# Attention in unrolled steps of two score tiles, with the keys' low part as two matmuls of 64 rows

## What was changed

Attention is unrolled into 32 units k of two score tiles (pair t = k // 4, batch, head; step u = k % 4 in the pair). A unit's two tiles share a PSUM twin of two banks; its maximum, its reciprocal and its copy of the transposed tiles are one instruction each. The two score twins alternate, and the transposed tiles have one twin; the context and the queries have a bank each, shared with the folds. For the second half of a batch's queries the high parts stand in rows 64 to 127 and the low parts in rows 0 to 63 of Q. K_lo is now multiplied with the high parts of the queries alone, in 64 rows: rows 0 to 63 for the first tile, rows 64 to 127 for the second. Q is double buffered, its splits are by halves (four instructions for two), raw weights have three slots (the first of them in the space of the expert weights, which are therefore loaded later), the folds are made up to two pairs ahead, `fold_f` is one matmul with a block-diagonal operand, and `project` is distributed anew in the last pair and behind it.

```diff
-        bank = [stack.enter_context(nc.psum_tensor(f"bank{i}", [P, 512], F32)) for i in range(8)]
+        twin = [stack.enter_context(nc.psum_tensor(f"twin{i}", [P, 2 * L], F32)) for i in range(4)]
+        bank = [twin[i // 2][:, i % 2 * L:(i % 2 + 1) * L] for i in range(8)]
...
-        A_hi = sb("A_hi", [P, NC, P], F32R)
-        A_lo = sb("A_lo", [P, NC, P], F32R)
+        A_hi = [sb(f"A_hi{i}", [P, NC, P], F32R) for i in range(SLOTS)]
+        A_lo = [sb(f"A_lo{i}", [P, NC, P], F32R) for i in range(SLOTS)]
...
-        Q = [sb(f"Q{h}", [P, TOK], F32R) for h in range(2)]
+        Q = [[sb(f"Q{i}{h}", [P, TOK], F32R) for h in range(2)] for i in range(2)]
         nmax = sb("nmax", [P, TILES])
         rsum = sb("rsum", [P, TILES])
         rinv = sb("rinv", [P, TILES])
-        prob = [sb(f"prob{i}", [P, L]) for i in range(4)]
+        prob = [sb(f"prob{i}", [P, NS, L]) for i in range(PROBS)]
         probT = [[sb(f"probT{b}{h}", [P, NL, S]) for h in range(2)] for b in range(B)]
...
+        def fold_bank(f):
+            return CTX_BANK if f < EARLY else Q_BANK
+        def score_pair(k):
+            return twin[k % 2][:, :].rearrange("p (c l) -> p c l", c=NS)
+        def halves(a, sc, at=None):
+            at = sc * DC if at is None else at
+            return a[at:at + DC, :].rearrange("p (b c n) -> p b c n", b=B, c=NS)[:, :, sc, :]
...
+            def exponentials(k):
+                act.wait_ge(s["max_made"], k + 1)
+                if k >= PROBS:
+                    act.wait_ge(s["transposed"], k - PROBS + 1)
+                for sc in range(NS):
+                    i = NS * (k % (TILES // NS)) + sc
+                    nc.scalar.activation(prob[k % PROBS][:, sc, :], score_pair(k)[:, sc, :], ACT.Exp,
+                                         bias=nmax[:, i:i + 1], accum_out=rsum[:, i:i + 1]).then_inc(s["exp_made"], 1)
+            def copy_probT(k):
+                t, b, h = unit_of(k)
+                act.wait_ge(s["transposed"], k + 1)
...
+            for k in range(ALL):
+                t, u = k // UNITS, k % UNITS
+                if k == 0:
+                    fold_hi(1)
+                if u == 1 and t:
+                    copy_ctx(t - 1, 0)
+                    if t < HP - 1:
+                        copy_B(t - 1)
+                    else:
+                        copy_B(HP - 2)
+                        copy_B(HP - 1)
+                if u == 2 and t + 1 < HP:
+                    q_hi(t + 1, 0)
+                    q_hi(t + 1, 1)
+                if u == 3 and t:
+                    copy_ctx(t - 1, 1)
+                exponentials(k)
+                if k == 3:
+                    fold_hi(2)
+                if u == 0 and EARLY <= t + 1 < HP:
+                    fold_hi(t + 1)
+                if k == UNITS + 2:
+                    act.wait_ge(s["small_loaded"], 48)
+                    copy(gate_hl[:, :, 0, :], gate_raw[:, :, :], "gate_hi")
+                    nc.scalar.activation(gain[:, :], gain_raw[:, :], ACT.Tanh).then_inc(s["gain_done"], 1)
+                if k >= 2:
+                    copy_probT(k - 2)
...
             def q_lo(t, h):
-                hold("q_hi", 2 * t + h + 1)
-                v.tensor_tensor(Q[h][DC:P, :], bank[5][DC * h:DC * h + DC, :], Q[h][0:DC, :].bitcast(F32),
-                                ALU.subtract).then_inc(s["q_lo"], 1)
+                hold("q_hi", NS * (2 * t + h + 1))
+                for sc in range(NS):
+                    v.tensor_tensor(halves(Q[t % 2][h], sc, DC - sc * DC), halves(bank[Q_BANK], sc, DC * h),
+                                    halves(Q[t % 2][h], sc).bitcast(F32), ALU.subtract).then_inc(s["q_lo"], 1)
...
+            def row_max(k):
+                hold("scored", k + 1)
+                v.tensor_reduce(nmax[:, at_unit(k)], score_pair(k), AX, ALU.max, negate=True).then_inc(s["max_made"], 1)
+            def normalise(k):
+                hold("exp_made", NS * (k + 1))
+                v.reciprocal(rinv[:, at_unit(k)], rsum[:, at_unit(k)]).then_inc(s["inv_made"], 1)
+                hold("inv_made", k + 1)
+                for sc in range(NS):
+                    i = NS * (k % (TILES // NS)) + sc
+                    v.tensor_scalar(prob[k % PROBS][:, sc, :], prob[k % PROBS][:, sc, :], rinv[:, i:i + 1], None,
+                                    ALU.mult).then_inc(s["normalised"], 1)
+            for k in range(ALL):
+                t, u = k // UNITS, k % UNITS
+                ahead = u == 3 and EARLY <= t + 2 < HP
+                if ahead:
+                    copy_rT(t + 2)
+                if k == 2:
+                    copy_rT(2)
+                row_max(k)
+                if k == 0:
+                    fold_lo(1)
+                if k == 2:
+                    copy_F(2)
+                if ahead:
+                    copy_F(t + 2)
+                if u == 1 and t:
+                    ctx_split_lo(t - 1, 0)
+                    if t < HP - 1:
+                        B_split_lo(t - 1)
+                    else:
+                        B_split_lo(HP - 2)
+                        B_split_lo(HP - 1)
+                if u == 2 and t + 1 < HP:
+                    q_lo(t + 1, 0)
+                    q_lo(t + 1, 1)
+                if u == 3 and t:
+                    ctx_split_lo(t - 1, 1)
+                if k:
+                    normalise(k - 1)
+                if k == 3:
+                    fold_lo(2)
+                if u == 0 and EARLY <= t + 1 < HP:
+                    fold_lo(t + 1)
+            normalise(ALL - 1)
...
+            def scores(k):
+                t, b, h = unit_of(k)
+                if k >= 2:
+                    hold("exp_made", NS * (k - 1))
+                if t == 0:
+                    hold("k_lo", b + 1)
+                if b == 0:
+                    hold("q_lo", NQ * t + NQ // 2 * (h + 1))
+                for sc in range(NS):
+                    mm(score_pair(k)[:, sc, :], Q[t % 2][h][:, rows_at(b, sc)], K_hi[:, b, :], start=True, stop=False)
+                for sc in range(NS):
+                    part = slice(sc * DC, sc * DC + DC)
+                    last = mm(score_pair(k)[:, sc, :], Q[t % 2][h][part, rows_at(b, sc)], K_lo[part, b, :], start=False,
+                              stop=True)
+                last.then_inc(s["scored"], 1)
+            def transposes(k):
+                if k == 0:
+                    hold("k_lo", B)
+                else:
+                    hold("probT_copied", k)
+                for sc in range(NS):
+                    hold("normalised", NS * k + sc + 1)
+                    for c in range(NL):
+                        at = c * S + sc * P
+                        last = nc.tensor.transpose(twin[2][:, at:at + P], prob[k % PROBS][:, sc, c * P:(c + 1) * P],
+                                                   ident)
+                last.then_inc(s["transposed"], 1)
+            def attend(t, b):
+                hold("probT_copied", t * UNITS + 2 * (b + 1))
+                if t + b:
+                    hold("ctx_lo", t * B + b)
+                else:
+                    hold("A_lo_made", EARLY)
+                for c in range(NL):
+                    for h in range(2):
+                        last = mm(bank[CTX_BANK][DC * h:DC * h + DC, 0:S], kv[:, b * NL + c, 0, :],
+                                  probT[b][h][:, c, :], start=(c == 0), stop=(c == NL - 1))
+                last.then_inc(s["attended"], 1)
...
-                mm(bank[i % 2][:, :], Q[h][:, rows], K_hi[:, b, :], start=True, stop=False)
-                mm(bank[i % 2][:, :], Q[h][:, rows], K_lo[:, b, :], start=False, stop=True).then_inc(s["scored"], 1)
...
+            for k in range(ALL):
+                t, u = k // UNITS, k % UNITS
+                scores(k)
+                if k == 0:
+                    fold_a(1)
+                if k == 1:
+                    fold_r(2)
+                if k == 2:
+                    fold_f(2)
+                if k == 3:
+                    fold_a(2)
+                if u == 3 and EARLY <= t + 2 < HP:
+                    fold_f(t + 2)
+                if u == 0 and EARLY <= t + 1 < HP:
+                    fold_a(t + 1)
+                if k >= 2:
+                    transposes(k - 2)
+                if u == 0 and t:
+                    attend(t - 1, 0)
+                    if t < HP - 1:
+                        fold_b(t - 1)
+                    else:
+                        fold_b(HP - 2)
+                        fold_b(HP - 1)
+                if u == 1 and t + 1 < HP:
+                    queries(t + 1)
+                if u == 2 and t:
+                    attend(t - 1, 1)
+                if u == 2 and EARLY <= t + 2 < HP:
+                    fold_r(t + 2)
+                if t == HP - 1 and u == 1:
+                    project(0, range(HP - 2))
+                if t == HP - 1 and u == 3:
+                    project(1, range(HP - 2))
+            project(0, (HP - 2,))
+            project(1, (HP - 2,))
```

(183 more changed lines are left out.)

204 lines of the change are left out of this document (100 added, 104 removed).

## The program it belongs to

```python
# attention, on layernorm(x); H = 16 heads, b = 2, s = 256, l = 512, d = 64
q_hk = (hidden_q @ Wq.T).reshape(b, s, H, K)
q_big = einsum('bshk,hkq->bshq', q_hk, w_kc_q)
kv_rope = kv_c * cos[None] + _rotate_half(kv_c) * sin[None]
q_r = einsum('bshq,hqr->bhsr', q_big, W_qr)
k_r = einsum('bld,hdr->bhlr', kv_rope, W_kr)
attn = softmax(einsum('bhsr,bhlr->bhsl', q_r, k_r))
ctx_c = einsum('bhsl,bld->bhsd', attn, kv_rope)
ctx_lat = einsum('bhsd,hkd->bshk', ctx_c, w_kc_kv)
out = ctx_lat.reshape(b, s, H * K) @ Wo.T
x = x + tanh(g_xattn) * out
# then x + tanh(g_ffn) * moe(layernorm(x)): the best 8 of 64 experts and a shared one
```

## The kernel as it stood

| what | value |
| --- | --- |
| time, median of 3 runs | 307.69 us |
| profiled execution: time, and its span | 307.21 us, 305.1 us |
| busy share of the span | PE 96%, PEld 76%, DVE 77%, ACT 52%, POOL 22% |
| granted TensorE clock | 1.00 (full) throughout |
| 60 to 100 us, busy | PE 40.00, PEld 26.84, DVE 32.19, ACT 29.95 us |
| chain that ended last | PE 88%, DVE 5%, DMA 2% |
| instructions | 5749 |

### Its profile

The page is one execution under the profiler, slowest core; times in us unless marked ns, Lnnn a source line. Parts: engine busy times, 40 slices in busy tenths (PEclk is TensorE's granted clock), DMA queues, the critical chain, the costliest instruction groups (busy, mean ns, idle before and its releaser), DMA issues.

```text
span 305.1 us, 5749 instructions
## 1 busy us (share of the span) xinstructions
PE 293.4 (96%) x1858; PEld 232.6 (76%) x1858; DVE 235.6 (77%) x485; ACT 157.5 (52%) x337; POOL 68.3 (22%) x48
## 2 busy tenths in 40 slices
PE   3898999999999999999999999999999999999995
PEld 3655767667676667676899888888888888888895
DVE  3588878787887878776667987778777887777876
ACT  2468877777777868788537323332233322333210
POOL 0800000000000000024120244334443344433420
PEclk9999999999999999999999999999999999999999
DMA  7922121212120300003110364455544455554102
GB/s 266 315 82 84 42 83 39 82 39 82 39 82 8 112 0 0 0 0 105 52 54 1 85 208 136 154 152 164 165 143 154 147 164 172 138 160 152 49 1 71
DMA packets 14428, 30.34 MB, mean 99 GB/s; under 512 B 2192, under 2 KB 2960, under 8 KB 14416
## 3 DMA queue, kind: packets, MB, share of 16 engines
q1 hardware_dynamic: 14416, 30.19, 31.9%
HBM read 29.52 MB, written 0.66 MB: 99 GB/s over the span
## 4 chain that ended last, share of the span: by engine, by line
PE 88%; DVE 5%; DMA 2%; ACT 1%; POOL 1%; issue 1%; SPq 1%; DVEq 0%; ACTq 0%; POOLq 0%
PE bank L930 29%; PE bank L981 14%; PE bank L848 10%; PE bank L836 9%; PE bank L828 7%; PE bank L829 4%; PE bank L790 4%; PE bank L866 4%; PE bank L767 2%; DMA ctx_sb<-in_ctx 2%; DVE nmax L549 1%; PE bank L778 1%; PE bank L748 1%; ACT prob L332 1%; DVE in_hi L690 1%
## 5 line engine op out<-in xcount | busy, mean ns | idle before, releaser
L255 POOL TENSOR_TENSOR ffn_lo<-ffn_raw,ffn_hi 128x768 fp32r<-128x768 f32 x33 | 61.3, 1858 | 206.8 <-ACT ffn_hi L290 206.8
L427 ACT ACTIVATE probT<-bank 128x512 f32<-128x512 f32 x32 | 19.1, 596 | 81.1 <-PE bank L930 81.1
L332 ACT ACTIVATE prob<-bank,nmax 128x512 f32<-128x512 f32 x64 | 44.1, 688 | 30.1 <-DVE nmax L549 29.9
L930 PE MATMUL bank<-nT_hi,ffn_hi 128*128 128x512 f32 (+1 forms) x144 | 54.6, 379 | 0.0
L930 PE MATMUL bank<-nT_hi,ffn_lo 128*128 128x512 f32 (+1 forms) x144 | 54.3, 377 | 0.0
L930 PE MATMUL bank<-nT_lo,ffn_hi 128*128 128x512 f32 (+1 forms) x144 | 54.2, 376 | 0.0
L549 DVE TENSOR_REDUCE nmax<-bank 128x1 f32<-128x512 f32 x64 | 44.0, 688 | 12.9 <-PE bank L829 11.1
L685 DVE TENSOR_TENSOR prob<-probT 128x512 f32<-128x512 f32 x29 | 45.4, 1565 | 2.2
L836 PE MATMUL bank<-con,prob 128*128 128x128 f32 x256 | 38.8, 274 | 1.0 <-DVE prob L558 1.0
L836 PEld LDWEIGHTS bank<-con,prob 128*128 128x128 f32 x256 | 31.1, 140 | 10.4 <-issue 1.5
L290 ACT ACTIVATE probT<-bank 128x512 f32<-128x512 f32 x64 | 37.7, 589 | 1.1 <-PE bank L836 1.1
(11 more groups left out here) (116 smaller groups left out, 435.9 us busy)
## 6 DMA issues: line engine op xcount, KB each, us to landing
ffn_raw<-in_w_experts SPq DMA_DIRECT2D x33, 384.0 KB, 3.4
probT<-routed SPq DMA_DIRECT2D x60, 128.0 KB, 2.9
raw_b<-in_w_fold_b SPq DMA_DIRECT2D x8, 320.0 KB, 3.1
raw_r<-in_w_fold_r SPq DMA_DIRECT2D x8, 288.0 KB, 2.9
raw_a<-in_w_fold_a SPq DMA_DIRECT2D x8, 288.0 KB, 2.8
x_sb<-in_x SPq DMA_DIRECT2D x2, 256.0 KB, 3.7
result<-fin SPq DMA_DIRECT2D x4, 128.0 KB, 1.8
con<-in_consts SPq DMA_DIRECT2D x1, 352.0 KB, 4.4
```

The costliest lines, as they stand in the source:

```text
L255: nc.gpsimd.tensor_tensor(ffn_lo[slot][:, :], ffn_raw[slot][:, :], ffn_hi[slot][:, :].bitcast(F32), ALU.subtract).then_inc(s["w_lo"], 1)
L332: nc.scalar.activation(prob[i % 4][:, :], bank[i % 2][:, :], ACT.Exp, bias=nmax[:, i:i + 1], accum_out=rsum[:, i:i + 1]).then_inc(s["exp_m ...
L930: last = mm(dst[:, cols], w, y[:, c, cols], start=(n == 0), stop=(n == 3 * NC - 1))
```

## Measured

Run time went up by 7.7%.

The changed kernel takes 331.83 us (median, 329.57 to 332.18) against 307.69 us; the ratio is 1.077, 95% interval 1.0746 to 1.0794. It is 7.7% slower. Its profiled execution took 331.56 us with a span of 329.7 us, 24.6 us more than the span before.

A forecast was written before the change was run, and what follows sets the result against it. The prediction took TensorE, never resting in attention, as the bound. Saving 8 to 10 us there, less 1.3 us a pair for the copy wait, left about 1.5 us faster: 306.2 us, range 299.5 to 311.5 us.

The forecast's parts named there:

- one new wait: Attention: with one twin buffer, the next step's transposes wait 0.6 to 0.7 us for the copy, twice a pair; 1.3 us.
- the chain from the scores to the end of the copy: Attention, from start of scores k: maximum at 0.98 us, 1.25, two exponentials of 0.69, copy of 1.0; 4.6 us.
- Its gain: Attention on TensorE: each two-tile step drops a 0.23 us pass and a 0.15 us weight load; 8 to 10 us overall.
- strongest way to the slow side, no overlap: Second score pass: halves do not overlap, adding 0.23 us in each of 32 steps; 311 us, no separate chance given.
- The forecast's sum: Whole kernel: TensorE gain of 8 to 10 us, less 1.3 us a pair given back; about 1.5 us faster.

The follow-up runs named there:

- the kernel with all three orders: Changed kernel with low-part split before the row maximum, second fold of pair 1 behind first queries, transposed-tile copy before exponentials in each pair's last step: 311.68 us, ratio 1.0114.

## Afterwards

### Why the prediction was wrong

The forecast was 306.2 us (299.5 to 311.5), a little faster; it measured 331.83 us, 24.1 us slower.

The main cause is that TensorE, which set the pace alone before, now stands still for other engines: it is idle for 32 us of its span and was for 12. Three changes of order that take waits away and leave all work in place brought the kernel from 331.83 to 311.68 us, 20.2 of the 24.1 us. In the profiles 7.5 of them lie in the five steady pairs, where the clock was full in every kernel. The others lie at the start and in the last pair, where the clock differed as well, and waits and clock are not told apart there. The largest single wait: the product for the output weights shares a PSUM bank with the queries, and the queries waited 1.16 us in each pair for VectorE to split it, behind a row maximum that now covers 1024 columns in one instruction of 1.23 us. Splitting before the maximum gave 319.8 us; the steady pairs went from 17.9 to 16.5 us each, and 16.2 was the time before the change.

- The forecast had one new wait: the single buffer of transposed tiles holds TensorE for 0.6 to 0.7 us twice a pair, and gives back nearly the whole gain. The mechanism was right (the chain from the scores to the end of the copy was put at 4.6 us and took 4.8, from 70.76 to 75.58 us), but it was taken for the only new wait; that is the step that failed. In the changed kernel the copy held TensorE once in a steady pair, 0.5 us, and beside it stood the 1.16 us named above and 0.3 us of the next fold for the split of the queries: about 2 us in a pair against 1.3 in the forecast. With the wait for the output weights gone, the copy held it 0.49 and 0.42 us a pair. The forecast looked only at the buffer of the transposed tiles, not at the bank that folds and queries share.
- Its gain was that two matmuls of 64 rows side by side drop a pass (0.23 us) and a weight load (put at 0.15 us, which its rows do not show), 1.2 to 1.5 us a pair. They ran side by side, and saved nothing. The two took 0.44 us where two full passes in a row took 0.47, and the high passes ahead of them became 0.09 us longer: in the trace the weight loads for 64 rows start only when the 128-row matmuls before them have all but ended. A step of two tiles took 1.10 us, against 1.14 for two single tiles before and 1.04 with the pass over 128 rows put back. TensorE's work in a steady pair was 16.23 us before, 15.9 in the changed kernel and 15.4 with the full pass put back (328.3 us in all). So the two-tile steps and the other edits saved 0.9 us, the halves took 0.5 of it back, and what was left is 0.35 us in place of 1.2 to 1.5. The Trainium skill, TensorEngine Tiling (Array Packing), section Key Properties, says that changing the tiling mode drains TensorE; the 0.37 us without a weight load before each pair agree with it. The forecast's strongest way to the slow side, no overlap, was therefore not what happened.
- The forecast's sum is also loose by itself: eight pairs at 1.2 to 1.5 us are 9.6 to 12 us and not 8 to 10, and with 1.3 us given back in each pair its "1.5 us faster" is the upper end.
- The forecast has no term for the start and for the stretch behind the last scores; together they are more than 10 us. Until the first scores +4.1 us: a fold put ahead of the first queries made TensorE wait 1.6 us there. Full pace came at 31.4 us instead of 15.7, which also lengthens pair 0 (16.0 us, where kernels with early full pace took 11.5). With the fold moved behind the queries it came at 15.5 us, and the kernel took 325.0 us. Behind the last scores +6.4 us: TensorE has 243 matmul records there instead of 210, 32.3 us busy instead of 27.95, and 2.1 us idle. The lines show 24 transposes instead of 12 and 34 attend matmuls instead of 26, since transposes trail by two steps of two tiles and the attend before them is whole and not half, and 78 output projections instead of 66, since fewer were done by then. That last part comes from comparing traces; no experiment took it away. It is what the kernel with all three orders still lacks (311.7 us, 34.3 against 27.95 us there), while in pairs 0 and 1 it is 2.6 us ahead of the kernel before.
- In the last pair the step without work behind its transposes let TensorE stand 2.0 us for the copy, and 3.5 us at a granted clock of 0.51 followed; from its first to its last scores the pair took 18.25 us instead of 13.84. With that wait and the two others gone it took 14.2 us.

It stays open why the changed kernel reached full pace only at 31.4 us. The kernels in which the wait of 1.6 us at the start was left in place, and only something later was changed, reached it at 18.7 to 19.9 us (once with another stretch at half soon after). Each has one profile, so that some microseconds of what the single edits gained (up to 4.4 us in pair 0) may be this and not the wait that they remove. The steady pairs, at full clock in every kernel, are free of it.

### What to carry to other kernels

When an engine is busy without a break, a change that gives it less work but makes the units coarser has to be checked wait by wait, and for every buffer that two users share, not only for the ones in the inner chain: here waits of 0.3 to 1.2 us, about 2 us in each steady pair, ate far more than the 0.35 us that TensorE was spared. A split or copy that frees a bank belongs ahead of the long instruction in the queue of its engine. Two matmuls of 64 rows placed between full ones can cost more than they save (0.13 us a step here); compare the distance to the next matmul, not the overlap inside the pair.

### What the runs showed of the hardware

Pauses of about 2 us in an otherwise busy stretch were often followed by half the clock. The changed kernel in the last pair (window and its length, then busy us of TensorE's matmuls and weight loads, VectorE, ScalarE and GpSimd, the granted clock, DMA share, GB/s):

```profile
144.00:146.40 2.40, 0.40 (x3) 0.10 (x3) 2.36 (x6) 2.33 (x5) 0.00 (x0) 1.00 0.00 0
146.40:147.40 1.00, 1.00 (x8) 0.83 (x8) 0.94 (x3) 0.98 (x3) 0.00 (x0) 1.00 0.00 0
147.40:150.90 3.50, 3.50 (x19) 2.03 (x20) 0.00 (x0) 2.11 (x4) 1.31 (x1) 0.51 0.00 0
```

TensorE is idle for 2.0 us, works again for 1 us at full clock, and then runs 3.5 us at half, though fully busy. In the kernel with the first fold moved, half clock came from 32.6 to 36.0 us, around the end of a pause of 2.27 us (30.6 to 32.9 us).

It is not certain each time. The profiles of the changed kernel and of the edits have ten pauses of 1.8 to 2.3 us behind the start; six were followed by half clock and four were not. Among the four are the changed kernel's own pause of 2.27 us in pair 1 (37.6 to 39.9 us) and both of the kernel with the split and the first fold reordered. Nor is so long a pause needed: with the copy moved ahead of the exponentials everywhere, the clock was at half from 22.1 to 29.0 us, and between its rise to full pace at 18.7 us and that stretch the longest pause was 1.4 us. In the kernel with all three orders the longest pause is 1.5 us, and the mean granted clock of its four runs was 0.999 to 1.000.

At the start the row of the granted clock reads 1.00 while matmuls of 512 columns follow each other at 0.43 to 0.5 us, which is half pace. Until full pace is reached the distances between matmuls tell the clock, and the row does not. In the changed kernel TensorE worked without a pause from 24.1 to 31.4 us before its pace rose.
